# Zero products in groups of two to four taken out of TensorE's order in a four-layer transformer kernel

**Profiler page.** One profiled execution on the slowest core, in us unless ns is written; L12 is line 12 of the kernel. 1 busy time (PEld: TensorE's weight loads), 2 busy tenths in 40 slices (PEclk: granted clock), 3 DMA queues, 4 the chain that ended last, 5 costly groups with the idle time before them and its releaser, 6 DMA issues.

```text
span 468.7 us, 11297 instructions; the slowest of 8 cores (461.7 to 468.7 us)
## 1 busy us (share of the span) xinstructions
PE 385.3 (82%) x4241; PEld 281.9 (60%) x4241; DVE 352.2 (75%) x784; ACT 289.1 (62%) x681; POOL 191.2 (41%) x139
## 2 busy tenths in 40 slices
PE   0988768797986979999998929897778969988887
PEld 0573447664774866678776926465456735565556
DVE  3769999889859477998677566899765458997763
ACT  1537589356975865984683624675592825774935
POOL 1699467858657398541102382001412170002020
PEclk9999999889977989999999987999998979999989
DMA  7953473475634363540000155100300000000000
GB/s 141 291 164 150 102 236 115 120 239 146 181 94 133 103 160 122 205 136 1 15 2 1 32 142 165 48 1 2 101 3 6 8 13 0 3 3 0 2 2 24
DMA packets 13486, 39.98 MB, mean 85 GB/s; under 512 B 1483, under 2 KB 4472, under 8 KB 13432
## 3 DMA queue, kind: packets, MB, share of 16 engines
q1 hardware_dynamic: 13432, 39.25, 28.4%
HBM read 38.99 MB, written 0.26 MB: 84 GB/s over the span
## 4 chain that ended last, share of the span: by engine, by line
PE 39%; DVE 28%; ACT 12%; POOL 10%; issue 7%; DMA 2%; SPq 1%; DVEq 0%; ACTq 0%; POOLq 0%
PE bank L568 10%; PE bank L570 9%; PE bank L569 9%; DVE turned L1116 6%; ACT probs L1029 5%; POOL self_w L1478 4%; PE bank L654 4%; DVE neg_max L1296 4%; PE bank L796 4%; DVE hidden L1133 3%; DMA vec<-in_vectors 2%; POOL ff_w L1478 2%; PE bank L782 2%; ACT turned L1040 2%; ACT L1075 1%
## 5 line engine op out<-in xcount | busy, mean ns | idle before, releaser
L1029 ACT ACTIVATE probs<-bank,neg_max 128x256 f32<-128x256 f32 (+1 forms) x256 | 82.9, 419 | 22.5 <-DVE neg_max L1296 20.8
L1500 POOL TENSOR_TENSOR rstd<-var_eps,minus_half 128x1 f32<-128x1 f32 x24 | 13.5, 568 | 158.9 <-DVE var_eps L1128 158.2
L1116 DVE TENSOR_TENSOR turned<-bank,turned 128x512 f16<-128x512 f32 (+1 forms) x96 | 64.1, 682 | 10.5 <-ACT turned L1040 9.9
L654 PE MATMUL bank<-zeros 128*128 128x512 f16 x243 | 66.8, 409 | 0.0
L1296 DVE TENSOR_REDUCE neg_max<-bank 128x2 f32<-128x512 f32 (+1 forms) x96 | 57.0, 613 | 10.9 <-PE bank L570 7.8
L796 PE MATMUL bank<-ident,probs 128*128 128x128 f32 (+1 forms) x384 | 57.3, 279 | 7.5 <-ACT probs L1029 6.6
L1040 ACT CAST turned<-bank 128x512 f16<-128x512 f32 (+1 forms) x96 | 54.6, 601 | 11.7 <-PE bank L796 9.3
L1478 POOL TENSOR_TENSOR cross_w<-staging,cross_w 128x1024 f16<-128x1024 f32 (+1 forms) x21 | 44.2, 2105 | 32.5 <-ACT cross_w L903 31.4
L796 PEld LDWEIGHTS bank<-ident,probs 128*128 128x128 f32 (+1 forms) x384 | 42.3, 143 | 21.1 <-ACT probs L1029 15.1
L1478 POOL TENSOR_TENSOR self_w<-staging,self_w 128x1024 f16<-128x1024 f32 x18 | 39.7, 2207 | 29.0 <-ACT self_w L903 28.0
L1478 POOL TENSOR_TENSOR ff_w<-staging,ff_w 128x1024 f16<-128x1024 f32 x18 | 38.7, 2152 | 24.6 <-ACT ff_w L903 24.3
(11 more groups left out here) (196 smaller groups left out, 1222.9 us busy)
## 6 DMA issues: line engine op xcount, KB each, us to landing
staging<-in_w SPq DMA_DIRECT2D x58, 512.0 KB, 5.0
staging<-in_mod_w SPq DMA_DIRECT2D x11, 512.0 KB, 4.4
rows<-in_out_b SPq DMA_DIRECT2D x12, 128.0 KB, 3.8
x<-in_x SPq DMA_DIRECT2D x1, 256.0 KB, 3.2
staging<-in_w SPq DMA_DIRECT2D x1, 256.0 KB, 2.8
out_dram<-x SPq DMA_DIRECT2D x2, 128.0 KB, 1.8
cond<-in_cond SPq DMA_DIRECT2D x1, 128.0 KB, 6.1
cos_t<-in_cos_t SPq DMA_DIRECT2D x1, 128.0 KB, 6.9
```

The costliest lines, as they stand in the source:

```text
L654: nc.tensor.matmul(banks[b][:], zeros[:, 0:P], zeros[:], start=True, stop=True)
L1029: last = nc.scalar.activation(probs[:, n % PROBS, r * w:(r + 1) * w], bank(name, k)[:, r * w:(r + 1) * w], ACT.Exp, bias=neg_max[:, n % 4, ...
L1116: return nc.vector.tensor_tensor(o, src, high, ALU.subtract)
```

**Starting point.**

| what | value |
| --- | --- |
| median of 3 runs | 470.53 us (470.44 to 471.11) |
| the profiled execution's own time | 470.47 us |
| span of its slowest core | 468.7 us |
| TensorE busy | 385.3 us (82%) |
| VectorE, ScalarE, GpSimd busy | 352.2, 289.1, 191.2 us |
| zero products (line 654) | 243 |
| mean granted clock of TensorE, slowest core | 0.945 |
| spans of the 8 cores | 461.7 to 468.7 us |

**Task.**

```python
for layer in range(4):
    h = norm(x) * (1 + scale1) + shift1
    x = x + attention(h @ Wq, h @ Wk, h @ Wv) @ Wo + bo          # 256 x 256 scores, 16 heads
    h = norm(x) * (1 + scale2) + shift2
    x = x + attention(h @ Wq2, ctx @ Wk2, ctx @ Wv2) @ Wo2 + bo2  # 256 x 77 scores
    h = norm(x) * (1 + scale3) + shift3
    x = x + act(h @ W1 + b1) @ W2 + b2                            # gelu; layer 1 gates: a * gelu(g)
```

**Patch.** In `PE_TEXT`, the 29 entries with a count of 2, 3 or 4 are left out, 76 zero products in all. The 21 entries with counts of 5 to 16 (159 zero products) and the 8 ahead of the list stay. The order of all other entries of TensorE, and the lists of the other engines, are the same. Since the texts are wrapped anew, the diff shows all lines of the list; this is its core:

```diff
--- before.py
+++ after.py
@@ PE_TEXT @@
-Z616 qa000 ka001 ka012 qa103 ka104 ya005 xa000 ka111 qa015 ya010 qa112 xa103 va000 Z602 ya104 va113 ya111 va104
-Sa0051 xa012 Z603 va011 xa112 Z602 Sa2045 Ta001 Ta102 Z607 Ta204 Ta301 Sa4052 Wa000 Sa6043 Wa101 Z605 Ta402 Ta503
-Sa0151 Ta600 Ta704 Ra103 Z603 Ra000 Wa202 Sa2114 Ta015 Wa300 Ta112 Oa00 Sa4131 Ta210 Ta315 Ra304 Oa10 Wa012 Ra200
...
-Sg411 Sg513 Tg310 Sg614 Wg015 Rg002 Tg411 Wg110 Tg513 Tg615 Sg714 Wg210 Z602 Tg711 Og00 Z703 Wg313 Z702 Rg015 Z602
-Hh0040 Og01 Z608 qh002 Hh0113 Z603 Sh005 Sh104 qh010 Sh201 Th002 Sh303 Kk005 Th100 Sh014 Th201 Th303 Z602 Sh110
-Sh212 Wh101 Th014 Sh313 Wh300 Th111 Th212 Wh000 Wh200 Wh111 Th313 Rh000 Wh014 Wh212 Wh313 Oh00 Vk000 Z704 Rh012
-Hi0013 Oh01 Z607 fi104 Hi0102 fi001 Z612 fi013 fi110 Oi00 Oi10 Oi01 Oi20 Oi11 Oi30 Oi21 Oi31 Z611 Hj0124 Hj0013 Z605
-kj010 vj012 kj001 qj004 vj003 qj010 Z604 Sj002 Z605 Sj101 Z606 Sj204 Tj003 Tj100 Sj302 Tj201 Sj404 Wj003 Z603 Sj500
...
-Tk011 Sk313 Wk205 Tk114 Wk302 Wk011 Tk210 Z602 Wk112 Tk311 Rk004 Wk213 Wk315 Ok00 Rk012 Z706 Ok01 Hl0001 Z609 Hl0134
-fl005 fl102 fl110 fl011 Ol00 Ol10 Ol20 Ol30 Ol01 Ol11 Ol21 Ol31
...
+Z616 qa000 ka001 ka012 qa103 ka104 ya005 xa000 ka111 qa015 ya010 qa112 xa103 va000 ya104 va113 ya111 va104 Sa0051
+xa012 va011 xa112 Sa2045 Ta001 Ta102 Z607 Ta204 Ta301 Sa4052 Wa000 Sa6043 Wa101 Z605 Ta402 Ta503 Sa0151 Ta600 Ta704
+Ra103 Ra000 Wa202 Sa2114 Ta015 Wa300 Ta112 Oa00 Sa4131 Ta210 Ta315 Ra304 Oa10 Wa012 Ra200 Wa115 Sa6132 Ta414 Ta510
...
+Z606 Sg201 Tg000 Tg104 Sg302 Tg203 Sg401 Tg300 Sg502 Tg403 Wg101 Sg600 Wg002 Tg504 Sg701 Sg013 Tg600 Sg114 Tg701
+Sg212 Wg205 Tg013 Sg310 Tg114 Wg305 Tg212 Sg411 Sg513 Tg310 Sg614 Wg015 Rg002 Tg411 Wg110 Tg513 Tg615 Sg714 Wg210
+Tg711 Og00 Wg313 Rg015 Hh0040 Og01 Z608 qh002 Hh0113 Sh005 Sh104 qh010 Sh201 Th002 Sh303 Kk005 Th100 Sh014 Th201
+Th303 Sh110 Sh212 Wh101 Th014 Sh313 Wh300 Th111 Th212 Wh000 Wh200 Wh111 Th313 Rh000 Wh014 Wh212 Wh313 Oh00 Vk000
...
+Tj310 Sj514 Sj612 Tj413 Sj715 Wj011 Tj514 Rj000 Tj612 Wj111 Tj713 Wj215 Oj00 Wj314 Rj011 Hk0020 Oj01 Z608 qk003
+Hk0154 Sk001 Sk102 Sk200 qk015 Tk003 Sk304 Tk101 Sk010 Tk205 Tk302 Sk114 Wk101 Wk003 Sk210 Tk011 Sk313 Wk205 Tk114
+Wk302 Wk011 Tk210 Wk112 Tk311 Rk004 Wk213 Wk315 Ok00 Rk012 Z706 Ok01 Hl0001 Z609 Hl0134 fl005 fl102 fl110 fl011 Ol00
+Ol10 Ol20 Ol30 Ol01 Ol11 Ol21 Ol31
...
```

**Outcome.** Run time went up by 0.96%.

The change makes the kernel slower: 474.24 us (470.96 to 482.20, 7 runs) beside 469.53 us (466.86 to 471.11, 7 runs) before, a ratio of 1.0096 with an interval of 1.0054 to 1.0138, or some 4.5 us.

What follows compares the result with a forecast made beforehand. TensorE was taken to bound most of the second half, sharing the bound with VectorE from 385 to 421 us. Three new clock falls cost 5.1 us against 3 us saved: 2 us slower, 472.5 us, range 465 to 478 us.

Steps and rivals of the forecast that it cites:

- the sign: Whole kernel: 2 us slower expected; chances 0.48 for slower by over 0.2%, 0.38 for faster by over 0.2%.
- new falls of TensorE's clock: Three, expected at 330 to 333 us, near 300 us and near 434 us, where removed groups also fill waits.
- the saving: On the chain of waits: removing zero products saves about 3 us; if the clock holds, this stands alone, about 467.5 us.
- four removed groups on the chain of waits: Largest removed groups, 1.40, 0.86, 0.66 and 1.72 us, 4.64 us together; half comes back, the rest waits for VectorE or ScalarE.
- the smaller groups: The other removed groups of zero products, expected to give another 1 us.
- The loss: Three new clock falls, each costing 1.7 us of TensorE's work, 5.1 us in all, against 3 us saved.

**Why the forecast had the sign right and one of its terms wrong.**

The forecast was 2 us slower (472.5 us): 5 us lost to new falls of TensorE's clock, 3 us saved on the path. Measured is about 4.5 us slower (ratio 1.0096, interval 1.0054 to 1.0138).

**The main cause is the granted clock.** Twelve of the 29 groups, 33 of the 76 zero products, fill waits at the ends of the self- and cross-attention stages of the last two layers. Without them TensorE waits idle there and the clock falls to its lower level, 1.2 instead of 2.4 GHz, earlier and for longer (granted 0.50 from 351 to 360 us on the slowest core, 0.70 and 0.73 from 351 to 357 us before); the products that follow, useful ones and the zero groups that stay, then take up to twice as long on the path. With only these twelve left out, a core's span was on average 6.0 us longer than before (469.0 against 463.0 us); with only the 17 others left out, 0.6 us, the ratio 1.0032 instead of 1.0096, and stage k 27.23 us instead of 30.50 us (27.31 us before). With the twelve kept in place but 64 instead of 512 columns wide, stage k took 30.80 us and the span was some 4.5 us longer: not the entries or their waits, but the time that they keep TensorE busy holds the clock. The Trainium skill, "TensorE: Matmul & The Clock Gate", section "What's actually happening", says that "the default state is throttled, and activity releases the throttle"; the narrow products agree, with the same group of eight zero products behind them taking 3.62 us instead of 1.89 us.

**The step that failed is the saving.** The forecast took four removed groups on the chain of waits, 4.64 us together, let half of it come back, and added 1 us for the smaller groups: 3 us. At the four places about 1 us came back. The 1.72 us group at the end of j left a wait of 1.41 us for VectorE's attention heads: from the last product before it to the transposes behind it took 1.69 us before and 1.58 us after the change. The 1.40 us group at the end of h gave back 0.7 us (1.66 and 0.95 us). The other two were read on a core with the same clock falls as before, with the 17 groups out that do not guard the clock in the late stages: four zero products at the start of j (0.86 us on the chain) became a wait of 0.85 us for VectorE's keys, and the score product began 1.18 us after the last projection, 1.19 us before; the three further on (0.66 us) gave back 0.2 us. A zero group on the chain was only the last to end; at three of the four places the other operand was ready at nearly the same time. The rest did not make up for it: with those 17 out, stages g and j together were 0.3 us shorter on that core, and the whole kernel was no faster, but 0.3% slower.

**The stages g and j looked shorter by 2.9 us after the change, and most of that was no saving by the removed products.** On the slowest cores stage j went from 45.9 to 43.8 us mainly because the fall at its head lasted 3.4 us and not 6.8 us. Between cores with the short fall, j took 44.1 to 44.2 us before and 43.8 us after; between cores whose fall at the head of g lasted 10.2 us, g took 47.9 to 48.2 us before and 47.4 us after. That leaves about 1 us for the removed products in these two stages, the 0.1 us at the end of j among it. With the 0.7 us at the end of h, of which the transposes at half clock behind it left 0.2 us, at most some 1.7 us of the 3 us can be found.

**The loss was sized about right, but not in its places, and that was luck.** Three new falls were expected: at the turn from g to h near 330 us, among the scores of g near 300 us, and in k near 434 us. Only the first came, at 324 us. The clock held at 1.00 near 300 and near 434 us, though TensorE was busy 1.75 and 1.98 of 3 us from 297 to 303 us. Instead, falls that were there grew, which the forecast had put at nothing: at the end of h from 3.4 to 13.7 us, and at the ends of j and k from 3.4 to 6.8 us. On the slowest cores the half-clock time of these falls and the one ahead of j went up by some 20 us (6.8 at the end of g, 10.3 at h, 3.4 each at j and k, less 3.4 ahead of j), twice the three falls of 3.4 us that were forecast. The price of each was lower: stage k had some 10 us more of half clock, 5 us of TensorE's work, and took 3.2 us longer, as TensorE also waits there for others. So stages h, i and k lost 6.0 us on the slowest cores, near the 5 us forecast.

**What stays open.** With the 17 other groups out, the kernel was still 0.3% slower (interval 0.1 to 0.55%), and with the nine of the first two layers alone out 0.6% (0.38 to 0.85%), 1.7 us in a core's span on average. In the traces no stage from g to k was longer for it. With the nine alone out, the last stage was 0.7 to 1.3 us longer on five of six cores; whether these groups cause that is not shown. So what the nine cost by themselves stays open. Putting them back into the changed kernel left stage k at 30.5 to 31.1 us and the span 4.9 us longer than before, so they are not what lengthens the late stages.

**What to carry to other kernels.**

Filler work on an engine whose clock follows its activity has two accounts: what it adds to the path, and what clock it buys for the work behind it; read the second from the granted clock of the stretches after it, and expect a loss to show up in work that was not touched. A removed piece saves only up to the next wait, so look at when the other operand was ready before booking the piece's length, even if it stands on the chain. Remove fillers by place, not by size: here 33 products at the stage ends and in cross-attention were worth some 6 us of a core's span, while stages g and j, with 20 among their scores taken out, were 0.3 us shorter on a core with the same falls.

**What was not expected of the hardware.**

Cores that run the same program on different data in one execution differ by which stretches the clock falls in, and a stage takes one of a few lengths accordingly: before the change, stage g took 44.8 to 44.9 us on two cores and 47.9 to 48.2 us on six, and the spans went from 461.7 to 468.7 us. The time of the kernel is that of the slowest of eight such cores, so a stage's length is compared only between cores with the same falls: stage j's 45.9 and 44.1 us, both before the change, lie 1.8 us apart, over a third of what the change did to the whole kernel.
